# Cross-attention on one core: values and ones side by side, normalised in token layout, values matmuls step by step

**Trace summary.** How to read it: one execution, slowest core, us unless ns; L and a number is a source line. 1 busy time by engine, 2 the same in 40 slices (tenths; PEclk the granted TensorE clock), 3 DMA queues, 4 the chain that set the end, 5 groups by cost and what they waited for, 6 DMA issues and landing times.

```text
span 1357.8 us, 22499 instructions
## 1 busy us (share of the span) xinstructions
PE 1230.3 (91%) x7682; PEld 864.5 (64%) x7682; DVE 566.6 (42%) x1414; ACT 645.3 (48%) x1629; POOL 377.6 (28%) x411
## 2 busy tenths in 40 slices
PE   7997889999738999976899999999999999999987
PEld 3554678888725666653466666766776666766665
DVE  1223521011015655533555555555545555455432
ACT  3332353434215666652455555555555545555442
POOL 2000500000053433203444333443334424342210
PEclk9999899999959999997899999999999999999999
DMA  5030739999440000000000000010010000000000
GB/s 169 16 104 0 256 92 330 329 311 331 168 157 16 9 10 1 2 2 18 1 1 1 1 1 2 0 47 1 1 48 32 1 9 1 8 8 9 1 9 23
DMA packets 57806, 85.82 MB, mean 63 GB/s; under 512 B 7485, under 2 KB 45713, under 8 KB 57713
## 3 DMA queue, kind: packets, MB, share of 16 engines
q1 hardware_dynamic: 55072, 77.41, 16.9%
q0 software_dynamic: 2640, 7.21, 1.5%
HBM read 74.38 MB, written 10.22 MB: 62 GB/s over the span
## 4 chain that ended last, share of the span: by engine, by line
PE 39%; issue 10%; POOL 3%; ACT 1%; DVE 1%; POOLq 0%; ACTq 0%; DVEq 0%; PEldq 0%
PE l_bank L1549 9%; PE l_bank L1609 9%; PE l_bank L1619 7%; PE l_bank L1570 3%; PE l_ps_o L1530 3%; PE l_ps_s L1503 3%; PE l_ps_t L1517 3%; PE l_ps_t L1562 2%; POOL l_R L1889 2%; POOL l_prob L1880 1%; PE l_bank L1594 1%; PE l_bank L1588 1%; ACT l_prob L1740 1%; POOL l_R L1902 0%; ACT l_probT L1747 0%
## 5 line engine op out<-in xcount | busy, mean ns | idle before, releaser
L1880 POOL TENSOR_TENSOR l_prob<-l_prob,l_rsum 128x768 f32<-128x768 f32 x64 | 94.0, 1469 | 412.1 <-DVE l_rsum L1966 412.1
L1549 PE MATMUL l_bank<-wqkv,l_hT 128*128 128x512 f32 x384 | 191.5, 625 | 3.8 <-ACT l_hT L1727 3.8
L1609 PE MATMUL l_bank<-l_centred,w 128*128 128x256 f32 (+1 forms) x704 | 161.1, 382 | 1.4 <-ACT l_centred L1793 1.4
L1740 ACT ACTIVATE l_prob<-l_prob,l_peak 128x128 f32<-128x128 f32 (+1 forms) x256 | 114.1, 448 | 73.7 <-DVE l_peak L1959 73.6
L1609 PEld LDWEIGHTS l_bank<-l_centred,w 128*128 128x128 f32 (+1 forms) x704 | 129.0, 188 | 21.2 <-issue 4.5
L1959 DVE CUSTOM_DVE_ANT_0 l_prob<-l_ps_s,l_mask 128x128 f32<-128x128 f32 (+1 forms) x256 | 75.9, 351 | 97.9 <-PE l_ps_s L1503 97.9
L1549 PEld LDWEIGHTS l_bank<-wqkv,l_hT 128*128 128x128 f32 x384 | 69.0, 195 | 72.5 <-issue 71.8
L1259 DVE TENSOR_REDUCE h_spaced<-h_ps_s 128x2 f32<-128x512 f32 x128 | 79.5, 685 | 47.7 <-PE h_ps_s L1006 46.7
L1619 PE MATMUL l_bank<-l_hid,w 128*128 128x256 f32 (+1 forms) x384 | 96.0, 395 | 0.7 <-DVE l_hid L2013 0.7
L1889 POOL TENSOR_TENSOR l_R<-l_AB 128x256 f32<-128x256 f32 x128 | 89.4, 724 | 11.3 <-DVE l_AB L1979 11.3
L643 PE MATMUL m_ps_h<-m_xt,m_w 128*128 128x128 f32 x736 | 87.3, 277 | 5.4 <-ACT m_hid L715 3.4
(11 more groups left out here) (205 smaller groups left out, 2021.5 us busy)
## 6 DMA issues: line engine op xcount, KB each, us to landing
m_w<-W SPq DMA_DIRECT2D x46, 1024.0 KB, 7.6
wqkv<-F_wqkv SPq DMA_DIRECT2D x2, 1536.0 KB, 6.4
sorted_x<-a_zeros SPq DMA_DIRECT2D x1, 2944.0 KB, 12.0
m_b<-b SPq DMA_DIRECT2D x23, 128.0 KB, 8.5
m_xr<-sorted_x SPq DMA_DIRECT2D x23, 128.0 KB, 5.9
sorted_y<-m_y POOLq DMA_DIRECT2D x23, 128.0 KB, 6.1
w<-F_w SPq DMA_DIRECT2D x2, 1386.0 KB, 8.9
a_ctx<-ctxT SPq DMA_DIRECT2D x4, 512.0 KB, 4.5
```

Of the source, the lines that this page charges most:

```text
L1549: mm = nc.tensor.matmul(ps("qkv"[n] + str(t), unit)[:], hT[:, c, t * P:(t + 1) * P], wqkv[:, c, n * INNER:(n + 1) * INNER], start=(c == 0) ...
L1609: mm = nc.tensor.matmul(to[0:m, n * S:(n + 1) * S], w1[:, c, start:start + m], centred[:, c, :], start=(c == 0), stop=(c == C - 1))
L1740: op = nc.scalar.activation(part, part, ACT.Exp, scale=-1.0, bias=peak[g % 2][:, e, w:w + 1], accum_out=sums[g % 2][:, e, w:w + 1])
L1880: nc.gpsimd.tensor_tensor(blocks, blocks, spread(rsum[g % 2][:, :, 1:4], P, 3), ALU.mult).then_inc(prob_done.sem, 1)
```

**Starting point.**

- median of 3 runs: 1359.2 us (1356.38 to 1360.29)
- the profiled execution, its own time: 1359.6 us
- its span in the trace: 1357.8 us
- TensorE matmuls (PE) busy over the span: 1230.3 us, 91%
- VectorE (DVE), ScalarE (ACT), GpSimd (POOL) busy: 566.6, 645.3, 377.6 us
- preparation of keys and values, first to last matmul: 141.0 to 187.6 us
- cross-attention, first scores to the last copy: 404.1 to 617.0 us

**Task.**

```python
def _L1_xattn_ref(x_query, x_context, Wq, Wkv, Wp, bp, ln_g, ln_b):
    q = (x_query @ Wq).reshape(B, Nq, H, D).transpose(0, 2, 1, 3)
    kv = (x_context @ Wkv).reshape(B, Nc, 2, H, D)
    k = kv[:, :, 0].transpose(0, 2, 1, 3)
    v = kv[:, :, 1].transpose(0, 2, 1, 3)
    q = layernorm(q, ln_g, ln_b)
    k = layernorm(k, ln_g, ln_b)
    q = q * SCALE
    attn = jnp.einsum('bhqd,bhkd->bhqk', q, k)
    attn = jax.nn.softmax(attn, axis=-1)
    out = jnp.einsum('bhqk,bhkd->bhqd', attn, v)
    out = out.transpose(0, 2, 1, 3).reshape(B, Nq, H * D)
    return out @ Wp + bp

# in reference():
x = x + jnp.tanh(g_xattn[1]) * _L1_xattn_ref(_layernorm(x, axis=-1), ctx_1024, ...)
```

**Modification.** A head's 32 columns of `values` now hold 16 columns of values and 16 of ones, so one set of matmuls gives a head's output and its sum of exponentials. They run in every step for the step before (`values`), with no matmuls of ones. VectorE copies the result out of its bank (`keep_o`); for two steps together TensorE turns it into token layout (`turn_o`), VectorE takes the reciprocals of the sums and scales (`scale_o`); once a unit TensorE turns it back (`turn_scaled_o`) and ScalarE copies it (`copy_oT`). The output projection, the second normalisation and the turning of x move to other steps; both turns of the queries' heads now share a step. `probT` has two buffers instead of three. In the preparation block, a round of ScalarE copies the values with one instruction instead of two, and copies the odd keys of the round before at its start instead of its end. The columns of the value and output weights are permuted on the host to match.

```diff
@@ preparation of keys and values, ScalarE
 def copy_values(n):
     act.wait_ge(v_ready.sem, v_ready.at(n, 1))
-    heads = ps_y[2][:].rearrange("p (t h e d) -> p t h e d", t=2, e=2, d=D1)
-    nc.scalar.copy(v_all[:, 2 * n:2 * n + 2, :, 0, 0:D1], heads[:, :, :, 0, :])
-    nc.scalar.copy(v_all[:, 2 * n:2 * n + 2, :, 1, D1:2 * D1], heads[:, :, :, 1, :]).then_inc(v_copied.sem, 1)
+    nc.scalar.copy(v_all[:, 2 * n:2 * n + 2, :, 0:D1],
+                   ps_y[2][:].rearrange("p (t h d) -> p t h d", t=2, d=D1)).then_inc(v_copied.sem, 1)
...
 for n in range(KVS):
+    if n > 0:
+        copy_odd_keys(n - 1)
     if n + 2 < KVS:
         square_keys(n + 2)
     if n + 1 < KVS:
         deviate_keys(n + 1)
         copy_values(n + 1)
-    if n > 0:
-        copy_odd_keys(n - 1)
@@ attend_heads
-RING = 3
+RING = 2
+HELD = 4
@@ attend_heads, TensorE: what the scores of two steps later wait for
 def score_banks_read(g):
     i, p = g // Q, g % Q
     if p == 0 and is_unit(i - 2):
-        pe.wait_ge(y_done.sem, y_done.at(i - 2, 1))
-    if p == 1 and is_unit(i - 1):
-        pe.wait_ge(added.sem, added.at(i - 1, 1))
+        pe.wait_ge(y_made.sem, y_made.at(i - 2, 1))
+    if p == 1 and is_unit(i + 3):
+        pe.wait_ge(x_made.sem, x_made.at(i + 3, 1))
     if p == 2 and is_unit(i + 2):
         pe.wait_ge(n_copied.sem, n_copied.at(i + 2, 1))
-    if p == 3 and is_unit(i + 3):
-        pe.wait_ge(x_made.sem, x_made.at(i + 3, 1))
-    if p == 0 and is_unit(i - 1):
-        pe.wait_ge(o_done.sem, o_done.at(i - 1, 6))
-    if p == 2 and is_unit(i):
-        pe.wait_ge(o_done.sem, o_done.at(i, 3))
+    if p == 3 and is_unit(i - 3):
+        pe.wait_ge(y_done.sem, y_done.at(i - 3, 1))
+    if is_step(g - 1):
+        pe.wait_ge(o_kept.sem, o_kept.at(g - 1, 1))
+    if p == 1 and is_unit(i - 1):
+        pe.wait_ge(o_scaled.sem, o_scaled.at(i - 1, 4))
+    if p == 3 and is_unit(i):
+        pe.wait_ge(o_scaled.sem, o_scaled.at(i, 2))
...
-def values(unit, c, g):
...
-    for kind in range(2):
...
-        for odd in range(2):
-            ring = (Q * unit + 2 * c + odd) % RING
-            for k in range(2):
-                for j in range(N):
-                    of = v_all[:, ST * unit + k, N * c + j, odd, :] if kind else ones[:, odd, :]
...
+def values(g):
+    unit, k = g // Q, g % Q
+    exps_read(g, N)
+    maxima_read(g + 2, 2)
+    score_banks_read(g)
+    for n in range(2):
+        for j in range(N):
+            mm = nc.tensor.matmul(ps_s[1][j * G:(j + 1) * G, 0:S], v_all[:, ST * unit + n, k * N + j, :],
+                                  probT[g % RING][j][:, n * S:(n + 1) * S], start=(n == 0), stop=(n == 1),
+                                  skip_group_check=True)
+    mm.then_inc(pv_ready.sem, 1)
+
+def turn_o(unit, c, g):
+    last = Q * unit + 2 * c + 1
+    pe.wait_ge(o_kept.sem, o_kept.at(last, 1))
+    maxima_read(g + 1, 3)
+    score_banks_read(g - 2)
+    for t in range(ST):
+        for n in range(2):
+            mm = nc.tensor.transpose(ps_s[2][:, (2 * t + n) * P:(2 * t + n + 1) * P],
+                                     o_held[(last - 1 + n) % HELD][:, t * P:(t + 1) * P], ident)
+    mm.then_inc(o_turned.sem, 1)
+
+def turn_scaled_o(unit, g):
+    pe.wait_ge(o_scaled.sem, o_scaled.at(unit, 4))
+    exps_read(g, 1)
+    turned_banks_read(g - 1)
+    for c in range(C):
+        for t in range(ST):
+            mm = nc.tensor.transpose(ps_t[0][:, c * S + t * P:c * S + (t + 1) * P], o_tok[:, t, c * P:(c + 1) * P], ident)
+    mm.then_inc(oT_turned.sem, 1)
@@ attend_heads, TensorE, tick(p), behind the scores and the turned scores
-    if p == 0 and is_unit(i - 2):
-        turn_out(i - 2, g)
-    if p == 0 and is_unit(i - 1):
-        values(i - 1, 1, g)
-    if p == 1 and is_unit(i - 1):
-        output(i - 1, g)
+    if p == 0 and is_unit(i - 2):
+        output(i - 2, g)
+    if p == 1 and is_unit(i + 3):
+        turn_x(i + 3, g)
     if p == 2 and is_unit(i + 2):
         turn_normed(i + 2, g)
-    if p == 2 and is_unit(i):
-        values(i, 0, g)
-    if p == 2 and is_unit(i + 1):
-        turn_heads(i + 1, 1, g)
-    if p == 3 and is_unit(i + 3):
-        turn_x(i + 3, g)
+    if p == 3 and is_unit(i - 3):
+        turn_out(i - 3, g)
+    if is_step(g - 1):
+        values(g - 1)
     if p == 3 and is_unit(i + 2):
         project(i + 2, g)
+    if p == 1 and is_unit(i - 1):
+        turn_o(i - 1, 1, g)
+    if p == 3 and is_unit(i):
+        turn_o(i, 0, g)
+    if p == 2 and is_unit(i - 1):
+        turn_scaled_o(i - 1, g)
     if is_step(g + 1):
         turn_low(g + 1)
     if p == 1 and is_unit(i + 1):
         turn_heads(i + 1, 0, g)
+        turn_heads(i + 1, 1, g)
@@ attend_heads, ScalarE
-def invert_sums(unit, c):
...
-    nc.scalar.activation(rec[:], ps_t[0][:, 0:S], ACT.Ln).then_inc(o_done.sem, 1)
...
-    nc.scalar.activation(rec[:], rec[:], ACT.Exp, scale=-1.0).then_inc(o_done.sem, 1)
+def copy_oT(unit):
+    act.wait_ge(oT_turned.sem, oT_turned.at(unit, 1))
+    act.wait_ge(out_ready.sem, out_ready.at(unit - 1, 1))
+    nc.scalar.copy(oT[:].rearrange("p c t -> p (c t)"), ps_t[0][:]).then_inc(oT_done.sem, 1)
@@ attend_heads, VectorE
-def finish_chunk(unit, c):
...
-    nc.vector.tensor_tensor(oT[:, c, :], ps_s[1][:, 0:S], rec[:], ALU.mult).then_inc(o_done.sem, 1)
+def keep_o(g):
+    dve.wait_ge(pv_ready.sem, pv_ready.at(g, 1))
...
+    nc.vector.tensor_copy(o_held[g % HELD][:], ps_s[1][:, 0:S]).then_inc(o_kept.sem, 1)
+
+def scale_o(unit, c):
+    dve.wait_ge(o_turned.sem, o_turned.at(unit, c + 1))
+    heads = ps_s[2][:].rearrange("p (t h n) -> p t h n", t=ST, n=G)
+    nc.vector.reciprocal(rec[:], heads[:, :, :, D1]).then_inc(o_scaled.sem, 1)
...
+    nc.vector.tensor_tensor(o_tok[:, :, c * P:(c + 1) * P].rearrange("p t (h d) -> p t h d", d=D1),
+                            heads[:, :, :, 0:D1], spread(rec[:], D1, 3), ALU.mult).then_inc(o_scaled.sem, 1)
@@ attend_heads, VectorE, tick(p), behind the maxima and (p == 0) sum_heads
-    if p == 0 and is_unit(i - 1):
-        finish_chunk(i - 1, 1)
-    if p == 1 and is_unit(i - 1):
-        add_output(i - 1)
-        average_y(i - 1)
-    if p == 2 and is_unit(i):
-        finish_chunk(i, 0)
-    if p == 3 and is_unit(i + 3):
-        make_x(i + 3)
-        average_x(i + 3)
+    if is_step(g - 1):
+        keep_o(g - 1)
+    if p == 0 and is_unit(i - 2):
+        add_output(i - 2)
+    if p == 1 and is_unit(i + 3):
+        make_x(i + 3)
+    if p == 1 and is_unit(i - 1):
+        scale_o(i - 1, 1)
+    if p == 2 and is_unit(i - 2):
+        average_y(i - 2)
+    if p == 3 and is_unit(i):
+        scale_o(i, 0)
+    if p == 3 and is_unit(i + 3):
+        average_x(i + 3)
```

More of the change, by code:

```diff
@@ L191, in _ @@
                 nc.gpsimd.memset(zeros[:], 0.0).then_inc(zeroed, 1)
-                nc.gpsimd.memset(sh["values"][:], 0.0)
+                nc.gpsimd.memset(sh["values"][:], 1.0)
             @block.tensor
@@ L833, in attend_heads @@
         k_all, v_all, x_tok = sh["keys"], sh["values"], sh["rows"]
-        ones = sb("ones", [P, 2, G])
         taken, moved = ([sb(f"{n}{i}", [P, ST, D]) for i in range(2)] for n in ("taken", "moved"))
@@ L845, in attend_heads @@
         probT = [[sb(f"probT{i}{j}", [P, 2 * S]) for j in range(N)] for i in range(RING)]
-        rec = sb("rec", [P, S])
+        o_held = [sb(f"o_held{i}", [P, S]) for i in range(HELD)]
+        rec = sb("rec", [P, ST, 2 * N])
+        o_tok = sb("o_tok", [P, ST, D])
         oT = sb("oT", [P, C, S])
@@ L850, in attend_heads @@
         ps_t = [pb(f"ps_t{j}") for j in range(N)]
-        ones_set = st.enter_context(nc.semaphore("h_ones_set"))
         rows_in = [st.enter_context(nc.semaphore(f"h_rows_in{i}")) for i in range(2)]
-        x_turned, x_made, x_normed = count("x_turned", 1), count("x_made", 1), count("x_normed", 2)
-        x_averaged, y_averaged, x_rstd_done, y_rstd_done = (count(n, 2) for n in (
-            "x_averaged", "y_averaged", "x_rstd_done", "y_rstd_done"))
+        x_turned, x_normed, x_rstd_done, y_rstd_done = (count(n, k) for n, k in (
+            ("x_turned", 1), ("x_normed", 2), ("x_rstd_done", 2), ("y_rstd_done", 2)))
+        x_made, y_made = count("x_made", 3), count("y_made", 3)
         n_turned, n_copied, q_ready, q_held, q_squared, q_summed, q_scaled = (count(n, 1) for n in (
@@ L861, in attend_heads @@
         low_turned, low_copied = count("low_turned", 1), count("low_copied", 1)
-        sums_ready, pv_ready, o_done = count("sums_ready", C), count("pv_ready", C), count("o_done", 3 * C)
-        out_ready, added, y_normed, y_turned, y_done = (count(n, 1) for n in (
-            "out_ready", "added", "y_normed", "y_turned", "y_done"))
+        pv_ready, o_kept = count("pv_ready", 1), count("o_kept", 1)
+        o_turned, o_scaled, oT_turned, oT_done = count("o_turned", C), count("o_scaled", 2 * C), count("oT_turned", 1), count("oT_done", 1)
+        out_ready, y_normed, y_turned, y_done = (count(n, 1) for n in ("out_ready", "y_normed", "y_turned", "y_done"))
```

(114 more changed lines are left out.)

16 lines of the change are left out of this document (5 added, 11 removed).

**Effect.** Faster: a run takes 1.5% less time than it did.

The changed kernel took 1338.26 us (median of 4 runs, 1336.87 to 1339.11) beside 1358.55 us for the kernel before in the same comparison: ratio 0.985, 95% interval 0.9837 to 0.9862, faster by 20.3 us (1.5%).

A forecast was written before the change was run, and what follows sets the result against it. The prediction took TensorE to bound the cross-attention stage, with little slack behind it. It summed -35.2 + 15.1 + 19.2 + 1.5 - 6.3 = -5.7 us to 1353.5 us, between 1341 and 1363 us.

The forecast's parts named there:

- TensorE bounds the stage, but with little slack behind it: Cross-attention stage, 404 to 618 us: TensorE busy nearly all the time, beside a per-step chain with 2.49 us of VectorE maxima.
- TensorE work, -30.9 us for the ones and +15.1 us for the transposes: Cross-attention: 512 matmuls with the ones removed, 30.9 us busy; 64 plus 32 transposes added, 15.1 us.
- The 4.3 us of idle time ahead of the matmuls with the ones: Cross-attention: TensorE's idle time before the removed matmuls, counted as saved with their 30.9 us, 35.2 us in all.
- 0.8 us of idle TensorE in 24 of the 32 steps, 19.2 us: Cross-attention: new waits of scores for the values' copy, the output step's addition, or reciprocal and scaling cost 19.2 us.
- Preparation, -6.3 us: Keys and values preparation: TensorE's 0.98 us wait per round for the odd keys' copy goes, saving some 6.3 us.
- The tail of the last unit, +1.5 us: End of cross-attention: a longer tail adds about 1.5 us, estimated from the length of a copy and a few transposes.
- The other side named, waits of 1.3 us in every step and 1376 us: Cross-attention: new waits reach 1.3 us in all 32 steps, 41.6 us instead of 19.2, giving about 1376 us.
- about 1340 us with hardly any such waits: Cross-attention: if the new waits of the scores hardly occur, the whole kernel takes about 1340 us.

**Why the prediction was right in direction and wrong in size.**

What makes the changed kernel 20.3 us faster: its preparation of keys and values is 7.1 us shorter and its cross-attention block 13.7 us shorter, by the two traces. In the preparation the cause is the order of two copies on ScalarE: with the odd keys' copy alone put back behind the values copy, which itself waits 3.25 us for its matmuls, 6.0 us came back (1344.24 us). In the block it is the smaller TensorE work of a unit together with the new place of one transpose group: from the first scores to the block's end TensorE was busy for 13.4 us less (185.6 to 172.3) and idle for only 1.5 us more (27.5 to 29.0). Running each step's values matmuls twice, 27.6 us of work, lengthened the block by 24.5 us, so TensorE work there costs nearly its length. With the second turn of the queries' heads put back into its old step the idle time was 37.2 us and the block took 236.67 us instead of 230.32, so 6.35 of the 13.74 us hang on that place, and 7.4 us remain for everything else. The two are not simply additive: in the steady part that place shortened a unit (one batch element, four steps) by 0.21 us in the kernel before (24.72 to 24.51) and by 1.0 us in the changed one (24.40 to 23.41).

Point by point, as the prediction put it:

- "TensorE bounds the stage, but with little slack behind it": right. Dropping three quarters of the matmuls with the ones from the kernel before, about 23 us of work, made the block 14.5 us shorter, and 5.2 us of the remainder showed up as a longer wait for VectorE's multiply of a chunk (7.0 us instead of 1.8).
- TensorE work, -30.9 us for the ones and +15.1 us for the transposes, together -15.8 us: right but for 2.4 us. TensorE's busy time from the first scores to the end of the block fell by 13.4 us. The 96 transposes took 15.4 us; a cost that the forecast left out is that the same values matmuls in groups of 16 took 34.3 us instead of 30.6 in groups of 32.
- The 4.3 us of idle time ahead of the matmuls with the ones, counted as saved: they went, but TensorE is now idle for 4.2 us ahead of the values matmuls, so this term came to nothing.
- "0.8 us of idle TensorE in 24 of the 32 steps, 19.2 us": this is the step that failed, twice over. First the size: the waits of the scores that the change brought add up to 11.2 us (6.0 for the scaled outputs, 4.7 for the added output, 0.5 for the copied values) in 19 steps. The output step does wait 0.78 us, but the step after it only 0.23 us, since the output turned there was kept a whole step before, and the turn of the heads, which also stands in that step, fills most of the time in which VectorE takes reciprocals and scales. With one of that step's two turns of the heads put back into the next step, the same wait was 0.67 us.
- Second, the term was taken gross. The kernel before had waits of its own at the same place, in its list of waits:

```profile
PE h_ps_s L1006 <- ACT h_qT L1197: 5.4, 8, 0.9
...
PE h_ps_s L1006 <- DVE h_oT L1269: 1.8, 7, 0.3
...
PE h_ps_s L1006 <- DVE rows L1304: 0.6, 1, 0.6
```

  These 7.8 us ended the same scores as the new waits do. In the changed kernel the first two are gone, and the third is part of the new 4.7 us. The forecast set off only the 4.3 us ahead of the matmuls with the ones. New less old is 11.2 - 7.8 = 3.4 us, which agrees with 0.41 us more idle time per unit in eight units. All idle time from the first scores to the end of the block grew by 1.5 us, where the forecast has -4.3 + 19.2 + 1.5 = 16.4 us. These 14.9 us are nearly the whole error of the sum (-5.7 us forecast, -20.7 us between the traces); the others nearly cancel: 2.4 us less work saved than forecast, and 0.8 us more gained in the preparation and 1.9 us ahead of the first scores.
- The direction: in the block the forecast came to -35.2 + 15.1 + 19.2 + 1.5 = +0.6 us, where the traces show -13.7. That the whole forecast was on the faster side rested on the preparation's 6.3 us alone, so for the block the direction was not foreseen.
- Preparation, -6.3 us "for good": right. With the order of the copies put back it lost 6.0 us; the two traces differ by 7.1 us where the experts begin, and the 184.47 us from there to the next block are the same in both.
- The tail of the last unit, +1.5 us: 0.9 us from the last call of `values`. Since the last matmuls with the ones are counted among the work removed, the values matmuls themselves are the fairer start, and from there it grew by 2.7 us (11.44 to 14.13).
- Not forecast: the first scores come 1.9 us sooner in the block. 0.95 us of it belong to the new place of the turn of the heads; the rest lies ahead of that turn and is no larger than the difference between runs of the same code there. The first four steps take 21.28 us instead of 25.33. The clock does not tell them apart: over these four steps the mean granted clock was 0.83 in the kernel before and 0.84 in the changed one. With the turn of the heads put back, the first four steps still took 21.29 us, so it is not that place. One group of matmuls with the ones, 1.93 us long, stood in these steps; the new order of the other calls is left for the rest of the 4.05 us, and was not tested by itself.
- The other side named, waits of 1.3 us in every step and 1376 us, did not come about. The sentence that followed it, about 1340 us with hardly any such waits, was the nearest; with none at all the sum gives 1334.3 us.

**What to carry to other kernels.**

Price a reordering net: for every instruction that gets a new wait, list what it waits for now, because the edit that adds the one can remove the other (here 11.2 us of new waits replaced 7.8 us of old ones). An idle gap of TensorE is worth filling with a transpose group that has to run anyway, and a good place for a group is the step whose end already waits for another engine: here one such group was worth 6.35 us of the block. An engine that runs its program in order and feeds two consumers should not hold a copy that is ready behind one that still has to wait: putting one short copy ahead of another on ScalarE was worth 6.0 us.

**What the runs showed of the hardware that was not expected.**

The granted clock rose at different times in the same code. The start of the preparation in the changed kernel, and in the one with the values matmuls run twice, whose code is the same there (columns: stretch, length, PE busy and instructions, granted clock, DMA share, GB/s):

```profile
141.00:144.00 3.00, 2.73 (x7) 0.50 0.93 294
144.00:147.00 3.00, 3.00 (x11) 0.64 0.39 148
```

```profile
137.00:141.00 4.00, 3.46 (x9) 0.53 0.91 253
141.00:144.00 3.00, 3.00 (x15) 1.00 0.47 178
```

The clock was at full speed (2.4 GHz) from 141 us on in one and rose only after 144 us in the other, from half speed (1.2 GHz) in both. From its first key matmul the preparation took 39.4 us in the one and 40.4 in the other, and that matmul itself came 3.6 us sooner (137.71 and 141.27 us), in code that is the same up to there. So a single run of one kernel should not be set against a single run of another when they differ by a few us. The Trainium skill, "TensorE: Matmul & The Clock Gate", What's actually happening, says that the slow level is the default and that activity releases it; these rows agree, with TensorE busy at half speed first in both. Why it was released earlier in one than in the other no run here shows.
